# The last batch's hidden rows scaled, rounded and turned by halves, and every engine's calls placed anew

**Profiler page.** The page is one execution under the profiler, slowest core; times in us unless marked ns, Lnnn a source line. Parts: engine busy times, 40 slices in busy tenths (PEclk is TensorE's granted clock), DMA queues, the critical chain, the costliest instruction groups (busy, mean ns, idle before and its releaser), DMA issues.

```text
span 981.5 us, 22541 instructions
## 1 busy us (share of the span) xinstructions
PE 880.1 (90%) x8575; PEld 546.3 (56%) x8674; DVE 817.0 (83%) x1520; ACT 712.5 (73%) x1188; POOL 428.2 (44%) x507
## 2 busy tenths in 40 slices
PE   6998878888898989898989899999999998987897
PEld 3456565655565656564556555556565555653453
DVE  4677688997889898998989898989797989897953
ACT  1147384667779797978788788888888878796665
POOL 2110203454454546353636463736364544545532
PEclk9999999999999999999999999999999999999999
DMA  9996360102313333323251616243333333222033
GB/s 359 393 403 224 127 224 13 61 23 62 107 45 94 87 95 86 90 87 89 78 104 65 116 65 115 68 99 82 84 63 101 74 92 79 88 75 73 14 65 97
DMA packets 119388, 107.21 MB, mean 109 GB/s; under 512 B 91792, under 2 KB 94720, under 8 KB 118128
## 3 DMA queue, kind: packets, MB, share of 16 engines
q1 hardware_dynamic: 116320, 100.64, 35.6%
q10 hardware_dynamic: 2336, 2.52, 0.8%
q0 software_dynamic: 624, 2.59, 0.7%
HBM read 65.62 MB, written 10.75 MB: 78 GB/s over the span
## 4 chain that ended last, share of the span: by engine, by line
PE 38%; DVE 20%; ACT 17%; issue 10%; DMA 5%; POOL 5%; SPq 2%; DVEq 0%; ACTq 0%; POOLq 0%
PE bank L653 10%; PE bank L673 8%; PE bank L590 7%; PE bank L582 4%; ACT arena L957 3%; DVE fs L1535 2%; ACT junk L1022 2%; PE bank L563 2%; ACT work L996 2%; PE bank L613 2%; DVE rows L1436 2%; DVE amax L1504 2%; DVE stats_wkv L1492 2%; ACT junk L1027 1%; DVE junk L1526 1%
## 5 line engine op out<-in xcount | busy, mean ns | idle before, releaser
L1858 POOL TENSOR_TENSOR work<-junk,lnw 128x512 f32<-128x512 f32 x128 | 175.2, 1387 | 182.7 <-DVE junk L1526 182.2
L653 PE MATMUL bank<-w_up_gate,qT 128*128 128x512 bf16 x967 | 227.0, 381 | 18.2 <-DMA qT<-q_tok 6.8
L653 PEld LDWEIGHTS bank<-w_up_gate,qT 128*128 128x128 bf16 x1024 | 95.2, 98 | 126.5 <-DMA qT<-q_tok 9.0
L957 ACT ACTIVATE arena<-bank 128x384 f32<-128x384 f32 x256 | 104.8, 497 | 32.6 <-PE bank L582 32.5
L673 PE MATMUL bank<-w_down,work 128*128 128x512 bf16 x470 | 112.1, 381 | 17.2 <-ACT junk L1022 6.7
L1027 ACT ACTIVATE junk<-junk,deq 128x512 f32<-128x512 f32 x128 | 92.6, 723 | 41.7 <-DVE junk L1526 41.3
L1526 DVE TENSOR_TENSOR junk<-bank,junk 128x512 f32<-128x512 f32 x128 | 85.0, 680 | 41.7 <-issue 25.0
L563 PE MATMUL bank<-wide,wq_sb 128*128 128x256 f32 x512 | 116.1, 385 | 1.3 <-DVE rows L1436 1.3
L613 PE MATMUL bank<-wo_sb,wide 128*128 128x512 f32 x256 | 113.9, 597 | 1.5 <-DVE wide L1429 1.5
L996 ACT ACTIVATE work<-work,fs 128x2048 f32<-128x2048 f32 x32 | 64.0, 2001 | 67.6 <-DVE fs L1548 67.6
L563 PEld LDWEIGHTS bank<-wide,wq_sb 128*128 128x128 f32 x512 | 97.2, 192 | 24.9 <-issue 11.8
(11 more groups left out here) (156 smaller groups left out, 1550.2 us busy)
## 6 DMA issues: line engine op xcount, KB each, us to landing
sums<-in_xT SPq DMA_DIRECT2D x8, 1024.0 KB, 9.8
wide<-in_xT SPq DMA_DIRECT2D x16, 512.0 KB, 4.6
wide<-wide SPq DMA_DIRECT2D x64, 128.0 KB, 2.1
out<-rows SPq DMA_DIRECT2D x32, 256.0 KB, 2.1
rows<-in_x SPq DMA_DIRECT2D x15, 512.0 KB, 3.6
ctx_T<-in_ctxT SPq DMA_DIRECT2D x15, 512.0 KB, 4.5
kv_b<-k_raw SPq DMA_DIRECT2D x64, 96.0 KB, 2.2
work<-in_wgT SPq DMA_DIRECT2D x4, 1024.0 KB, 13.9
```

The source lines that it names most:

```text
L653: last = te.matmul(bank[4 + k % 4][:, :], qT[:, c, t * P:(t + 1) * P], w_up_gate[:, m, c, cols], start=c == 0, stop=c == NC - 1)
L957: se.activation(prob[:, :, QUAD * c + j, :], bank[j][:, 0:NW * P].rearrange("p (k q) -> p k q", k=NW), ACT.Sigmoid, scale=float(1.0 / np.s ...
L1858: ge.tensor_tensor(hid_w[:, t, cols], hid[:, n % 2, :], lnw[:, cols], op=ALU.mult).then_inc(z_set.sem, 1)
```

**Timings so far.**

| what | value |
|---|---|
| median of 3 runs | 987.75 us (984.48 to 991.34) |
| the profiled execution | 982.83 us, span 981.5 us, mean granted clock 0.991 |
| busy share PE, DVE, ACT, POOL | 90%, 83%, 73%, 44% |
| one turn of the loop, 553.0 to 603.6 us | PE 46.7, DVE 45.2, ACT 41.4, POOL 25.6 us busy of 50.6 |
| VectorE rounding 512 columns to bf16 (L1515) | 0.43 us |

**Task.**

```python
# x, ctx: (16, 256, 512) float32
# 1. windows of 128 tokens, 64 apart, 16 heads of 32, one shared key and value head
#    (low rank, rotary, then rounded to 255 steps over the whole tensor)
p = sigmoid(Qw @ Kw.T / sqrt(32)); wout = (p / (p.sum(-1) + 1e-8)) @ Vw
#    overlapping halves of neighbouring windows are blended linearly
x = x + out @ wo.T
# 2. WKV scan over time, channel by channel: k = layernorm(x), v = ctx
y = (A * p + E * vt) / (A * q + E)        # p, q decayed by w at each step, bonus u for the present one
x = x + y
# 3. feed-forward with 2048 hidden columns, weights rounded to -1, 0, 1 and rows to 8 bits
h = silu(bit_linear(n, w_gate)) * bit_linear(n, w_up)
h = ln_weight * h * rsqrt(mean(h * h) + 1e-6)
x = x + bit_linear(h, w_down)             # a row is scaled by 127 / its largest absolute value
```

**Modification.** Of the last batch alone, the peak of a tile is taken by quarters (`last_peak`) and then over the four results; ScalarE scales a half at a time (`last_scale`), VectorE instead of ScalarE rounds it (`last_round`), and each half is turned as soon as it is rounded. The other batches keep their operations and their sizes. Apart from that, the calls of all five programs are reordered: at the start, in the loop and behind it. In TensorE's loop `gate_up(.,1,0)` now stands ahead of the four `dens`, and the four `nums` stand together; `spin` has other counts. In VectorE's loop the first rotation stands ahead of `values`, `peak(g,0)` ahead of `keys_grid` and `output(h,0)`, and `hidden(g,1,2)` ahead of `wkv_residual(f,0)`. ScalarE issues `wkv_inverses(w,1)` ahead of `logs(b,1)`, and has `scale_hidden` and `round_hidden` of a first tile ahead of `set_keys`.

```diff
@@ -337,7 +339,10 @@
                 sy.dma_start(qT[:, :, t * P:(t + 1) * P], q_tok[:, t, :], transpose=True).then_inc(tok_T[t].sem, 16)
 
         def turn_hidden(f, t, k):
-            sy.wait_ge(h_quant.sem, h_quant.at(f, t))
+            if f == B - 1:
+                sy.wait_ge(tail_quant.sem, tail_quant.at(0, 2 * t + k))
+            else:
+                sy.wait_ge(h_quant.sem, h_quant.at(f, t))
             if f == 0:
                 sy.wait_ge(w_tern[DOWN].sem, w_tern[DOWN].at(0))
             else:
...
-        scores(3, 0)
-        spin(1, 8, 2)
-        down(0, 0, 0)
         scores(3, 1)
         down(0, 1, 0)
         scores(3, 2)
         down(0, 0, 1)
         scores(3, 3)
+        down(0, 1, 1)
+        dens(3, 0)
+        dens(3, 1)
+        dens(3, 2)
+        gate_up(1, 1, 0)
+        nums(3, 0)
+        nums(3, 1)
+        dens(3, 3)
+        nums(3, 2)
+        nums(3, 3)
         for i in range(4, B):
-            b, w, f, g, h = i, i - 1, i - 2, i - 3, i - 4
-            dens(w, 0)
-            dens(w, 1)
-            down(h, 1, 1)
-            dens(w, 2)
-            dens(w, 3)
-            nums(w, 0)
-            gate_up(g, 1, 0)
...
@@ -822,7 +822,7 @@
             gate_up(f, 0, 0)
             gate_up(f, 0, 1)
             wkv_keys(w)
-            spin(f, 4, 2)
+            spin(f, 4, 3)
             gate_up(f, 0, 2)
             gate_up(f, 0, 3)
             scores(b, 0)
@@ -832,29 +832,29 @@
             scores(b, 2)
             down(g, 1, 0)
             scores(b, 3)
-        gate_up(13, 1, 0)
-        dens(15, 0)
-        dens(15, 1)
-        dens(15, 2)
-        down(12, 1, 1)
-        nums(15, 0)
-        dens(15, 3)
-        nums(15, 1)
-        nums(15, 2)
+            gate_up(f, 1, 0)
+            dens(b, 0)
+            down(g, 1, 1)
+            dens(b, 1)
+            dens(b, 2)
+            dens(b, 3)
+            nums(b, 0)
+            nums(b, 1)
+            nums(b, 2)
+            nums(b, 3)
         gate_up(13, 1, 1)
-        nums(15, 3)
         gate_up(13, 1, 2)
         gate_up(13, 1, 3)
         wkv_back(14, 0)
         wkv_back(14, 1)
         attention_out(15, 0)
+        spin(13, 16, 6)
         attention_out(15, 1)
         gate_up(14, 0, 0)
-        spin(14, 2, 1)
...
         gate_up(15, 1, 1)
         gate_up(15, 1, 2)
         gate_up(15, 1, 3)
-        spin(15, 16, 12)
+        spin(15, 16, 6)
         down(15, 0, 0)
+        spin(15, 16, 5)
         down(15, 0, 1)
         down(15, 1, 0)
         down(15, 1, 1)
...
@@ -996,6 +997,12 @@
             se.activation(hid_w[:, t, :], hid_w[:, t, :], ACT.Copy, scale=col[t]["qscale"], bias=MAGIC).then_inc(
                 h_scaled.sem, 1)
 
+        def last_scale(t, k):
+            half = slice(k * I // 2, (k + 1) * I // 2)
+            se.wait_ge(h_scale.sem, h_scale.at(B - 1, 4 * t + 3))
+            se.activation(hid_w[:, t, half], hid_w[:, t, half], ACT.Copy, scale=col[t]["qscale"], bias=MAGIC).then_inc(
+                tail_scaled.sem, 1)
+
         def round_hidden(f, t):
             se.wait_ge(h_scaled.sem, h_scaled.at(f, t))
...
@@ -1190,38 +1197,38 @@
             logs(b, 0)
             wkv_logs(w, 1)
             inverses(b, 0)
+            wkv_inverses(w, 1)
             logs(b, 1)
             logs(b, 2)
-            wkv_inverses(w, 1)
             inverses(b, 1)
-        logs(15, 3)
-        inverses(15, 2)
-        inverses(15, 3)
-        silu(13, 1, 0)
-        silu(13, 1, 1)
-        squares(13, 1, 0)
-        silu(13, 1, 2)
-        squares(13, 1, 1)
-        silu(13, 1, 3)
-        squares(13, 1, 2)
-        squares(13, 1, 3)
-        scale_hidden(13, 0)
+            logs(b, 3)
+            inverses(b, 2)
+            inverses(b, 3)
+            silu(f, 1, 0)
+            squares(f, 1, 0)
+            silu(f, 1, 1)
+            silu(f, 1, 2)
+            squares(f, 1, 1)
+            silu(f, 1, 3)
+            squares(f, 1, 2)
+            squares(f, 1, 3)
+            scale_hidden(f, 0)
+            round_hidden(f, 0)
         scale_tokens(14)
         scale_hidden(13, 1)
-        round_hidden(13, 0)
         round_hidden(13, 1)
         silu(14, 0, 0)
...
         silu(15, 0, 1)
         squares(15, 0, 0)
         silu(15, 0, 2)
         squares(15, 0, 1)
+        round_hidden(14, 1)
         silu(15, 0, 3)
         squares(15, 0, 2)
         squares(15, 0, 3)
         silu(15, 1, 0)
-        scale_hidden(15, 0)
+        squares(15, 1, 0)
+        last_scale(0, 0)
         silu(15, 1, 1)
-        squares(15, 1, 0)
         silu(15, 1, 2)
         squares(15, 1, 1)
         silu(15, 1, 3)
+        last_scale(0, 1)
         squares(15, 1, 2)
         squares(15, 1, 3)
-        round_hidden(15, 0)
-        scale_hidden(15, 1)
-        round_hidden(15, 1)
+        last_scale(1, 0)
+        last_scale(1, 1)
 
     def vector_program(ve):
         def constants():
...
@@ -1531,9 +1538,24 @@
             if f:
                 ve.wait_ge(h_norm.sem, h_norm.at(f - 1, t))
             ve.tensor_reduce(col[t]["ms"], fs[:, t, 0:NF], AX.X, ALU.add).then_inc(sq_sum.sem, 1)
-            ve.wait_ge(z_set.sem, z_set.at(f, NF * t + NF - 1))
-            ve.tensor_reduce(col[t]["am"], hid_w[:, t, :], AX.X, ALU.max, apply_absolute_value=True).then_inc(
-                h_peak.sem, 1)
+            if f == B - 1:
+                ve.wait_ge(tail_peak.sem, tail_peak.at(0, NF * t + NF - 1))
+                ve.tensor_reduce(col[t]["am"], peaks[:, t, :], AX.X, ALU.max).then_inc(h_peak.sem, 1)
+            else:
+                ve.wait_ge(z_set.sem, z_set.at(f, NF * t + NF - 1))
+                ve.tensor_reduce(col[t]["am"], hid_w[:, t, :], AX.X, ALU.max, apply_absolute_value=True).then_inc(
+                    h_peak.sem, 1)
+
+        def last_peak(t, n):
+            ve.wait_ge(z_set.sem, z_set.at(B - 1, NF * t + n))
+            ve.tensor_reduce(peaks[:, t, n:n + 1], hid_w[:, t, n * FN:(n + 1) * FN], AX.X, ALU.max,
+                             apply_absolute_value=True).then_inc(tail_peak.sem, 1)
+
+        def last_round(t, k):
+            half = slice(k * I // 2, (k + 1) * I // 2)
+            ve.wait_ge(tail_scaled.sem, tail_scaled.at(0, 2 * t + k))
+            ve.wait_ge(hid_turned[t][k].sem, hid_turned[t][k].at(B - 2))
+            ve.tensor_scalar(hid_q[:, t, half], hid_w[:, t, half], MAGIC, None, ALU.subtract).then_inc(tail_quant.sem, 1)
 
...
         for i in range(4, B):
             b, w, f, g, h = i, i - 1, i - 2, i - 3, i - 4
             rope(w, 1)
+            rotate(w, 0)
             values(f)
-            rotate(w, 0)
+            scan(f, 0)
             rotate(w, 1)
-            scan(f, 0)
             scan(f, 1)
             hidden(g, 0, 2)
             hidden(g, 0, 3)
             join(f)
+            peak(g, 0)
+            keys_grid(b)
             output(h, 0)
-            keys_grid(b)
-            peak(g, 0)
             output(h, 1)
             refine(f, 0)
             quotient(f, 0)
@@ -1698,8 +1720,8 @@
             quotient(f, 1)
             blend_windows(w, 3)
             hidden(g, 1, 1)
+            hidden(g, 1, 2)
             wkv_residual(f, 0)
-            hidden(g, 1, 2)
             wkv_residual(f, 1)
             hidden(g, 1, 3)
             wkv_norm(f)
...
@@ -1777,17 +1799,29 @@
         hidden(15, 0, 0)
         hidden(15, 0, 1)
         hidden(15, 0, 2)
+        last_peak(0, 0)
+        last_peak(0, 1)
+        last_peak(0, 2)
         hidden(15, 0, 3)
+        last_peak(0, 3)
         peak(15, 0)
+        hidden(15, 1, 0)
+        last_peak(1, 0)
         output(14, 0)
         hidden_scale(15, 0)
         output(14, 1)
-        hidden(15, 1, 0)
+        last_round(0, 0)
         hidden(15, 1, 1)
         hidden(15, 1, 2)
         hidden(15, 1, 3)
+        last_peak(1, 1)
+        last_peak(1, 2)
+        last_peak(1, 3)
         peak(15, 1)
+        last_round(0, 1)
         hidden_scale(15, 1)
+        last_round(1, 0)
+        last_round(1, 1)
         output(15, 0)
         output(15, 1)
...
```

More of the change, by code:

```diff
@@ L382, in sync_program @@
         load_x(0)
+        load_x(1)
         load_small()
-        load_x(1)
         load_columns(0)
+        load_columns(1)
+        load_x(3)
         load_columns(2)
-        load_columns(1)
         load_x(2)
-        load_x(3)
         load_columns(3)
+        load_columns(4)
+        store_trig(0)
+        load_x(5)
         load_x(4)
-        load_columns(4)
-        load_x(5)
-        store_trig(1)
[L395 to L403, removed]
+        load_columns(5)
+        load_x(6)
+        load_columns(6)
+        load_wq()
+        load_x(7)
+        load_columns(7)
+        load_keys(0)
+        load_weights(GATE, 1)
+        load_queries(0)
+        load_weights(GATE, 3)
+        store_trig(1)
+        next_residual(1)
         load_weights(GATE, 0)
-        load_queries(0)
-        store_trig(5)
         load_weights(GATE, 2)
-        next_residual(1)
+        turn_queries(0, 0)
+        next_keys(0)
+        turn_queries(0, 1)
```

(199 more changed lines are left out.)

163 lines of the change are left out of this document (76 added, 87 removed).

**Forecast.** The prediction took the serial end, once per run, and the loop's twelve turns of about 50.6 us to decide the time. It summed 987.75 - 3 (end) - 6 (loop) - 1 (start) = 977.8 and predicted 978.5 us, between 969.5 and 988.

**After the run.** The kernel now needs 0.77% more time.

The changed kernel took 994.06 us (median of 20 runs, 987.66 to 999.02), the one before 986.22 us beside it (20 runs, 982.38 to 991.34, and one of 2163.38). The ratio is 1.0077, with a 95% interval of 1.0062 to 1.0092: slower by 0.8%, where 978.5 us was forecast.

The account below looks back on a forecast made before the run.

Parts of the forecast that it names:

- The loop gains 0.5 us a turn, 6 us in all: Loop, twelve turns of about 50.6 us: TensorE's filled gap, rotation ahead and one product fewer save 0.5 us each, 6 us.
- a gap of 0.56 us filled: TensorE's loop: it stood 0.56 us before the first sum of probabilities; a gate-and-up group now fills that.
- the weighted sums together: TensorE's loop: four weighted sums run together, with fewer changes between products of 32 and 128 columns; no separate size.
- The rotation ahead of the value product helps: VectorE's loop: rotation ahead of the value product contributes to the expected 0.5 us a turn; no separate size.
- the way to the other side: Loop: VectorE, rotating first, stands about 0.9 us a turn for its transfer, eleven us in all, giving 996 us; no separate chance.
- The turning back waits for GpSimd's fourth weighting, and ScalarE's order brings that forward: Loop: the turning back waits for the fourth weighting, ending at 629.7; ScalarE's new order brings it forward only about 0.3 us.
- one product fewer: Loop, between the turning back and the norm: one product fewer contributes to the expected 0.5 us a turn.
- The peak by quarters gains nothing: End: last quarter's peak takes about 0.65 us, but 1.8 us follow; factor ready near 968.2 as before, gaining about nothing.
- The halves give 3 us: End: first half scales in 1.0 us instead of 2.01, rounds in about 0.7 instead of 1.92; 3 us booked.
- The booked end of the products: End: second turn lands near 973.5 and its eight products end near 975.5 instead of 978.6.
- The start gains 1 us: Start, reordered throughout: booked at 1 us gained.

**Why the prediction was wrong.**

The main cause of the 0.8%: three orders ahead of the scans made each turn of the loop 1.1 us longer, 50.95 to 52.04 us and a little more. VectorE rotates first and stands 1.52 us for the turned queries; the queue issues a hidden turn between the halves of the queries' turn, and ScalarE makes the exponentials behind a second square. With these three put back and all else changed, the kernel took 980.07 us, 0.58% less than the one before; with these three alone put into the kernel before, it took 999.78 us, 1.36% more. Over the same eleven turns the trace of the first took 564.7 us, that of the second 574.0, the kernel before 564.8 and the changed kernel 580.0. So the three orders cost 9.2 us there, and the other 5.9 of the changed kernel's trace are mostly three stretches of TensorE at half clock. Which of the three orders is needed was not tried one by one. By the rows the wait is VectorE's own: the first half of the queries is issued at the same time behind either order, and the second rotation waits for nothing. But VectorE's order alone put back took 1003.19 us, with waits of 1.09 us for the later exponentials and 1.23 us for the later second half.

- **The loop gains 0.5 us a turn, 6 us in all: the step that failed.** A turn lost 1.1 us. What was booked came from TensorE: a gap of 0.56 us filled, the weighted sums together. With TensorE's order of before put back into the changed kernel a turn still took 52.2 us; with it left changed and the three orders put back, 50.9 us. TensorE's order is worth nothing, because the turn is set by VectorE, and the filled gap returned as a wait later in the turn: 0.59 us ahead of the turning back of the WKV result with the three orders put back, where TensorE had no wait before. In the changed kernel it stood 1.39 us ahead of the up half of a later group, which needs a hidden product; with TensorE's order of before 0.38.
- **The rotation ahead of the value product helps.** It was booked as part of the gain, with its wait as the way to the other side: 0.9 us a turn and 996 us. That side is the one that came. The wait was 1.52 us in all, where the two waits it replaced had been 0.9 together, so the joins, VectorE's last operations of this stretch, ended 0.5 us late. The other 1.0 us up to the first blend was not foreseen: VectorE's three operations on SBUF operands behind the joins met GpSimd's products twice instead of once (1.56 and 1.64 us against 0.69). Later in the turn 0.4 us of it came back. That 996 us is near the 994.06 measured is luck: one wait was mis-sized, the meetings were missing, and the half clock was too. The forecast itself, 978.5 us, lies 0.7 above its sum without a term for it.
- **The turning back waits for GpSimd's fourth weighting, and ScalarE's order brings that forward.** In the kernel before TensorE had no wait ahead of the turning back. The weighting came 0.3 us later behind the table load, not 0.3 earlier, and the turning back now waited 0.25 us for VectorE's blend behind the late operations: it began 24.8 to 25.0 us behind the table load instead of 23.84. From there to the norm, where one product fewer was to help, it was 3.5 us instead of 3.4.
- **The peak by quarters gains nothing: right.** The sum of squares and GpSimd's four steps came behind it. The scaling began 5.01 us behind the last hidden product instead of 4.57; one of GpSimd's steps took 0.71 us instead of 0.19 beside VectorE's rounding.
- **The halves give 3 us: right in kind, mis-sized.** Scaling and rounding of the first half took 1.87 us against 3.95 for the whole, a gain of 2.1 as booked. The booked end of the products, 5.5 us behind the first turn's start (970.0 to 975.5), leaves 1.9 us for that turn to land, as the sixteen products take 3.6. It took 3.3 to land and 3.44 to the first product, where it had needed 2.87 before. The gain was 1.1 us. The last batch's part by itself on the kernel before showed none of it in its one trace, since the last products ran at half clock there (5.30 us instead of 3.6).
- **The start gains 1 us: not shown.** Up to batch 3 it was 1.0 in the two traces, but two traces with the start of before differ by as much (323.8 and 324.8 us to that mark), and four others with the changed start reached it at 322.0 to 326.0, as it lies inside the loop, whose orders move it.
- **Half clock was not in the forecast.** Three turns of the changed kernel's trace held such a stretch and took 1.6 to 1.9 us more each than turns of 52.21 us. With TensorE's order of before, or with VectorE's rounding of keys and values (`keys_grid`) back ahead of the peak, the traces had none in the loop, and the kernels took 989.70 and 990.79 us with turns of the same length. What causes them is open. Just ahead of the three stretches TensorE had stood 1.55 to 1.56 us for a hidden product; but it stood 1.56 to 1.69 us at the same place in three other turns of that trace and ran on at full clock.

**What to carry to other kernels.**

In a loop where one engine is 89% busy, follow that engine through a turn and ask of each moved call what its input waits for: here a rotation put ahead of a product stood for a transfer that the product had covered, and a gap filled on TensorE decided nothing. Half a microsecond of delay is not only half a microsecond when operations of two engines lengthen each other: look at which of them then fall together. An order over several engines is one thing: putting back VectorE's part of it alone made the kernel slower than with all of it or with none (1003.19 us against 994.06 and 986.22). And ask where a gain lies before it is credited: the kernel of 980.07 us has the loop of before, to 0.1 us, with another start and end.

**What the runs showed of the hardware.**

- In the loop VectorE's `refine` and `quotient` (128x512 float32, both tensor operands in SBUF) took 0.68 to 0.69 us when they began while GpSimd rested, and 1.45 to 1.64 us when they began 0.1 to 0.4 us behind the start of GpSimd's product of 128x448 or 128x512; they then ended 0.55 us behind that product. Begun 0.8 us behind its start, they took 0.94 to 1.03. VectorE's product of 128x384 with one operand in PSUM took the same 0.54 us beside GpSimd's products. The Trainium skill, GPSIMD Engine Reference, section Specifications, says that GpSimd's SBUF interfaces are shared with VectorE, with contention for VectorE's instructions that have two SBUF inputs or run in a mode with two ports. The traces agree for two inputs, as above. A rescaling of 128x352 with one input took 1.38 us instead of 0.34 in some turns; no run here shows which mode it ran in.
- A transposing transfer of half a tile's hidden rows held the queue for 1.26 us and landed 3.1 to 3.3 us behind its issue at the end of the changed kernel.
- With the changed end TensorE stood 2.3 to 2.4 us ahead of the last sixteen products in six kernels; it ran them in 3.6 us in four and in 5.3 in two. The waits do not tell them apart: 2.27 to 2.36 us ahead of 3.6, and 2.30 and 2.34 ahead of 5.3.
